# Six of thirteen band loads moved to GpSimd's queue, and the squares of x1 moved to ScalarE, in a local-attention layer

**Profile.** The page is one execution under the profiler, slowest core; times in us unless marked ns, Lnnn a source line. Parts: engine busy times, 40 slices in busy tenths (PEclk is TensorE's granted clock), DMA queues, the critical chain, the costliest instruction groups (busy, mean ns, idle before and its releaser), DMA issues. The chain is left out here.

```text
span 3025.5 us, 157519 instructions
## 1 busy us (share of the span) xinstructions
PE 2683.5 (89%) x64345; PEld 2408.9 (80%) x64345; DVE 2270.3 (75%) x3787; ACT 1501.4 (50%) x2220; POOL 1717.0 (57%) x2324
## 2 busy tenths in 40 slices
PE   7879999898898988988989899888889999859999
PEld 3368888887888887888888788888788888849998
DVE  8967777776777777777777677777677777738888
ACT  4445555554555555555555455555455555513332
POOL 2046776766766766666666677666667777620000
PEclk9979999999999999999999999999999999979999
DMA  6547777777777777777777778777777878738777
GB/s 248 214 136 221 226 230 222 226 216 220 214 223 219 228 222 227 203 223 213 224 215 218 206 220 226 217 217 220 207 222 218 231 223 228 223 97 223 220 220 198
DMA packets 629667, 650.76 MB, mean 215 GB/s; under 512 B 46560, under 2 KB 461220, under 8 KB 625064
## 3 DMA queue, kind: packets, MB, share of 16 engines
q1 hardware_dynamic: 483496, 569.16, 63.6%
q10 hardware_dynamic: 145664, 73.41, 9.8%
HBM read 188.34 MB, written 152.06 MB: 113 GB/s over the span
## 5 line engine op out<-in xcount | busy, mean ns | idle before, releaser
L849 DVE TENSOR_TENSOR v_s<-ps_v,v_s 128x768 f16<-128x768 f32 x768 | 734.2, 956 | 469.7 <-ACT v_s L764 457.6
L764 ACT ACTIVATE v_s<-ps_v 128x768 f16<-128x768 f32 x768 | 622.0, 810 | 864.6 <-PE ps_v L662 854.6
L696 PE MATMUL ps_y<-band,vt 117*64 117x45 f16 (+1 forms) x40960 | 885.0, 205 | 179.9 <-issue 142.4
L696 PEld LDWEIGHTS ps_y<-band,vt 117*64 117x64 f16 x40960 | 816.6, 117 | 261.9 <-issue 208.4
L662 PE MATMUL ps_v<-wv_h,xn 128*128 128x128 f16 x9216 | 929.7, 222 | 45.2 <-issue 26.4
L662 PE MATMUL ps_v<-wv_l,xn 128*128 128x128 f16 x4608 | 834.2, 222 | 9.1 <-issue 9.1
L905 POOL TENSOR_TENSOR an<-e,ri 128x648 f32<-128x648 f32 x256 | 483.4, 1888 | 618.3 <-issue 335.1
L662 PEld LDWEIGHTS ps_v<-wv_h,xn 128*128 128x128 f16 x9216 | 749.6, 99 | 86.2 <-issue 35.7
L662 PEld LDWEIGHTS ps_v<-wv_l,xn 128*128 128x128 f16 x4608 | 458.7, 100 | 29.4 <-issue 8.2
L918 POOL TENSOR_TENSOR a_s<-an,a_s 128x648 f16<-128x648 f32 x256 | 376.3, 1470 | 112.2 <-ACT a_s L797 105.6
L672 PE MATMUL ps_l<-wq_h,xn 128*128 128x324 f16 x1024 | 303.6, 309 | 30.7 <-issue 13.0
(11 more groups left out here) (199 smaller groups left out, 2937.4 us busy)
## 6 DMA issues: line engine op xcount, KB each, us to landing
vt<-v_s SPq DMA_DIRECT2D x1024, 234.0 KB
a_scratch<-a_s SPq DMA_DIRECT2D x128, 648.0 KB, 6.1
vt<-v_s SPq DMA_DIRECT2D x256, 216.0 KB
band<-a_scratch SPq DMA_DIRECT2D x896, 50.6 KB
band<-a_scratch ACTq DMA_DIRECT2D x768, 50.6 KB
xc<-in_x SPq DMA_DIRECT2D x32, 1024.0 KB, 4.8
x_in<-in_x SPq DMA_DIRECT2D x256, 128.0 KB, 4.6
x_scratch<-x_s ACTq DMA_DIRECT2D x256, 128.0 KB, 4.3
```

Source lines behind the costliest of these rows:

```text
L696: last = pe.matmul(o[:, col:col + hi - lo, r:r + 3], vt[0:KT, slot // 2, t, row, 64 * h:64 * h + 64], win[:, h, l, lo:hi, :], start=tile = ...
L764: act.activation(vp[:, :, :, 0, :], ps_v[(u + g) % 2][:, 0:768].rearrange("p (q h d) -> p q h d", q=3, d=HD), ACT.Copy).then_inc(vhi_done, 1)
L849: dve.tensor_tensor(vp[:, :, :, 1, :], ps_v[(u + g) % 2][:, 0:768].rearrange("p (q h d) -> p q h d", q=3, d=HD), vp[:, :, :, 0, :], ALU.su ...
```

**Old kernel.**

- time, median of three: 3,043.47 us (3,041.99 to 3,054.46)
- the profiled execution: 3,027.19 us, span 3,025.5 us
- steps in the main stage: 102 in the 1,000 us from 1,000 to 2,000 us
- busy, 1,500 to 2,000 us: TensorE 447.8 us, VectorE 368.6, ScalarE 265.4, GpSimd 337.6
- granted TensorE clock there: 0.98
- DMA share there: 0.77, 219 GB/s

**Reference program.**

```python
x = x + _L0_conv_ref(_gn(x), w_qkv, w_v, w_proj)      # layer 0
x = x + _L1_conv_ref(_gn(x), gamma, beta, W)          # layer 1, binarized 3x3 convolution
...
# layer 0: every pixel attends, in 4 heads, over the 9 values of its 3x3 patch
att = softmax(einsum('bhwc,oc->bhwo', x, w_qkv).reshape(B, N, 4, 9, 9) * scale)
v   = einsum('pij,bnpj->bnpi', w_v, patches(x))       # one 128x128 matrix per patch position
out = einsum('bhnpq,bhnqd->bhnpd', att, v)
y   = fold(out)                                       # the 9 results are added to their 9 pixels
return einsum('bhwc,oc->bhwo', y, w_proj)
...
def _gn(v):  # needs, per image and group of 4 channels, the mean and the variance, so the sums of x1 and of x1 squared
```

**Change tried.** The six loads with odd index go from ScalarE in the odd step to GpSimd at the end of the even step, with a semaphore of their own. ScalarE squares x1 into a second half of its buffer after it has issued the store of x1, and GpSimd adds both halves to one accumulator with one instruction of 512 columns. The copy of one pair of row ends becomes an addition of zeros.

```diff
# TensorE, ahead of the band matmuls
-                                pe.wait_ge(s_ra[slot // 2], 16 * JT * (it + 1))
+                                pe.wait_ge(s_ra[slot // 2], 16 * (JT + 1) // 2 * (it + 1))
+                                pe.wait_ge(s_rp[slot // 2], 16 * (JT // 2) * (it + 1))
# ScalarE
-                            if u % 2 == 1 and valid(i, u, -2):
-                                after(act, y_done, least(i, s - 4))
-                                load_bands(i, u, slice(0, 4))
...
-                            if u % 2 == 1 and valid(i, u, -2):
-                                load_bands(i, u, slice(4, 6))
...
+                                after(act, stat_done, s - 9)
+                                act.activation(x1_s[:, slot, 1].rearrange("p r c -> p (r c)"),
+                                               x1_s[:, slot, 0].rearrange("p r c -> p (r c)"), ACT.Square).then_inc(sq_done, 1)
# GpSimd
+                        def load_bands(i, u):
+                            slot, it = place(i, u, -1)
+                            half = slot // 2
+                            av = a_d[half].rearrange("(j t) (q c) -> j q t c", j=JT, q=K2)
+                            for j in range(1, JT, 2):
+                                pool.dma_start(band[K2 * j:K2 * (j + 1), half, :, j:j + 3, :].rearrange("q t m c -> q t (m c)"),
+                                               av[j]).then_inc(s_rp[half], 16)
...
-                            if valid(i, u, -7):
-                                pool.tensor_tensor(sq_p, sq_p, x1_sq[:], ALU.add).then_inc(stat_done, 1)
...
+                            if valid(i, u, -7):
+                                pool.wait_ge(sq_done, s - 6)
+                                after(pool, stat_done, s - 7)
+                            if u % 2 == 0 and valid(i, u, -1):
+                                slot, it = place(i, u, -1)
+                                after(pool, y_done, least(i, s - 4))
+                                pool.wait_ge(s_wa[slot // 2], 16 * (it + 1))
+                            if valid(i, u, 2):
                                 pool.wait_ge(xhi_done, s + 3)
                                 pool.tensor_tensor(rows[:, 1, :, TILES:TILES + W], xv, rows[:, 0, :, TILES:TILES + W],
                                                    ALU.subtract).then_inc(xlo_done, 1)
+                            if valid(i, u, -7):
+                                slot, it = place(i, u, -7)
+                                acc_p = acc[:, bass.ds(it // IPI, 1)].rearrange("p a k c -> p (a k c)")
+                                pool.tensor_tensor(acc_p, acc_p, x1_s[:, slot].rearrange("p k r c -> p (k r c)"), ALU.add).then_inc(stat_done, 1)
+                            if valid(i, u, 2):
                                 pool.wait_ge(xlo_done, s + 3)
...
-                                pool.tensor_tensor(x1_sq[:], x1p, x1p, ALU.mult).then_inc(sq_done, 1)
...
-                                pool.tensor_copy(rows[:, :, :, 0:TILES - 1], rows[:, :, :, W + 1:W + TILES]).then_inc(ends_done, 1)
+                                pool.tensor_tensor(rows[:, :, :, 0:TILES - 1], rows[:, :, :, W + 1:W + TILES], zeros[:],
+                                                   ALU.add).then_inc(ends_done, 1)
                                 pool.tensor_copy(rows[:, :, :, W + TILES + 1:XW], rows[:, :, :, TILES:2 * TILES - 1]).then_inc(ends_done, 1)
-                            if valid(i, u, -6):
-                                pool.tensor_tensor(sum_p, sum_p, x1p, ALU.add).then_inc(sq_done, 1)
+                            if u % 2 == 0 and valid(i, u, -1):
+                                load_bands(i, u)
```

More of the change, by code:

```diff
@@ L220, in build_kernel @@
         gn_bias = sb("gn_bias", [P, B], F32)
-        acc_sum = sb("acc_sum", [P, B, 256], F32)
-        acc_sq = sb("acc_sq", [P, B, 256], F32)
+        acc = sb("acc", [P, B, 2, 256], F32)
         wbin = sb("wbin", [P, K2, C], F16)
@@ L238, in build_kernel @@
             spread = sb("spread", [P, JT, TILES], F32, l0)
+            zeros = sb("zeros", [P, 2, 2, TILES - 1], F16, l0)
             carry = sb("carry", [P, 2, 2, 256], F32, l0)
@@ L331, in _ @@
                         pool.memset(carry[:], 0.0).then_inc(s_cst, 1)
-                        pool.memset(acc_sum[:], 0.0).then_inc(s_cst, 1)
-                        pool.memset(acc_sq[:], 0.0).then_inc(s_cst, 1)
+                        pool.memset(zeros[:], 0.0).then_inc(s_cst, 1)
+                        pool.memset(acc[:], 0.0).then_inc(s_cst, 1)
                         pool.memset(band[:, 0].bitcast(U32), 0).then_inc(s_cst, 1)
@@ L507, in build_kernel @@
                 x_keep = sb("x_keep", [P, XR, 4, 2, C], F32, c)
-                x1_s = sb("x1_s", [P, 4, 2, C], F32, c)
-                x1_sq = sb("x1_sq", [P, 256], F32, c)
+                x1_s = sb("x1_s", [P, 4, 2, 2, C], F32, c)
                 xf = sb("xf", [P, 2, W], F32, c)
@@ L528, in build_kernel @@
                 s_ra = [sem(f"band_loaded{k}", c) for k in range(2)]
+                s_rp = [sem(f"band_by_pool{k}", c) for k in range(2)]
                 s_st = [sem(f"x1_stored{k}", c) for k in range(4)]
@@ L747, in _ @@
                     def _(act):
[L748 to L755, removed]
                         def values_hi(i, u, g):
@@ L806, in step @@
                                 act.wait_ge(x1_done, s - 5)
-                                act.dma_start(x1_d[bass.ds(2 * s - 12, 2)].rearrange("r w c -> w r c"), x1_s[:, slot]).then_inc(s_st[slot], 16)
+                                act.dma_start(x1_d[bass.ds(2 * s - 12, 2)].rearrange("r w c -> w r c"), x1_s[:, slot, 0]).then_inc(s_st[slot], 16)
+                                after(act, stat_done, s - 9)
+                                act.activation(x1_s[:, slot, 1].rearrange("p r c -> p (r c)"),
+                                               x1_s[:, slot, 0].rearrange("p r c -> p (r c)"), ACT.Square).then_inc(sq_done, 1)
                         run_steps(act, step)
@@ L869, in step @@
                                 after(dve, stat_done, s - 9)
-                                dve.tensor_tensor(x1_s[:, slot].rearrange("p r c -> p (r c)"), ps_m[:, 0:256],
+                                dve.tensor_tensor(x1_s[:, slot, 0].rearrange("p r c -> p (r c)"), ps_m[:, 0:256],
                                                   x_keep[:, bass.ds(it % XR, 1), slot].rearrange("p a r c -> p (a r c)"), ALU.add).then_inc(x1_done, 1)
@@ L924, in step @@
                                                    ALU.subtract).then_inc(xlo_done, 1)
-                                pool.wait_ge(xlo_done, s + 3)
-                            if valid(i, u, -6):
[L927 to L932, removed]
-                                pool.tensor_tensor(x1_sq[:], x1p, x1p, ALU.mult).then_inc(sq_done, 1)
-                            if valid(i, u, 2):
-                                pool.tensor_copy(rows[:, :, :, 0:TILES - 1], rows[:, :, :, W + 1:W + TILES]).then_inc(ends_done, 1)
+                            if valid(i, u, -7):
[3 more added lines that the diff above has]
+                            if valid(i, u, 2):
+                                pool.wait_ge(xlo_done, s + 3)
+                                pool.tensor_tensor(rows[:, :, :, 0:TILES - 1], rows[:, :, :, W + 1:W + TILES], zeros[:],
+                                                   ALU.add).then_inc(ends_done, 1)
                                 pool.tensor_copy(rows[:, :, :, W + TILES + 1:XW], rows[:, :, :, TILES:2 * TILES - 1]).then_inc(ends_done, 1)
-                            if valid(i, u, -6):
-                                pool.tensor_tensor(sum_p, sum_p, x1p, ALU.add).then_inc(sq_done, 1)
+                            if u % 2 == 0 and valid(i, u, -1):
+                                load_bands(i, u)
                         run_steps(pool, step)
@@ L945, in build_kernel @@
         sign2 = sb("sign2", [P, 2], F32)
-        norm_params(nc, "d", B, NPIX, float(H * W), EPS_GN, [acc_sum[:, :, 0:C], acc_sum[:, :, C:2 * C]],
-                    [acc_sq[:, :, 0:C], acc_sq[:, :, C:2 * C]], ones, group, gn_scale[:], gn_bias[:],
+        norm_params(nc, "d", B, NPIX, float(H * W), EPS_GN, [acc[:, :, 0, 0:C], acc[:, :, 0, C:2 * C]],
+                    [acc[:, :, 1, 0:C], acc[:, :, 1, C:2 * C]], ones, group, gn_scale[:], gn_bias[:],
                     (gam[:], bet[:], EPS_BN, theta[:], sign2[:]))
```

**Forecast.** TensorE was taken to bound the main stage. Losing 1.0 to 1.5 us a pair and winning back 0.5 to 0.9 gave net 0.5, times 128 pairs 64 us slower; the forecast was 3,095 us, 2,980 to 3,220.

**Effect.** The edit cost 3.1% of the run time.

The changed kernel took 3,128.53 us (median of 4 runs, 3,119.1 to 3,134.15) against 3,042.73 us for the kernel before beside it: ratio 1.0307, 95% interval 1.0269 to 1.0345, so about 3.1% slower. The profiled execution has a span of 3,127.2 us.

The account below looks back on a forecast made before the run.

Parts of the forecast that it names:

- Issues by GpSimd of 1 us each, 6 us a pair: End of GpSimd's even step: the six moved band loads were estimated at 1 us an issue, 6 us a pair.
- GpSimd held up makes the row ends late, and the third values group of the even step waits: Odd step's rows come 2 to 4 us late, slack about 1 us; TensorE loses 1.0 to 1.5 us a pair.
- TensorE wins back 0.5 to 0.9 us a pair in band waits: Ahead of the band matmuls: TensorE's 124 us over 107 waits would shrink by 0.5 to 0.9 us a pair.
- GpSimd saves 0.7 us a step by the merged sums: On GpSimd: a square and two sums, 2.09 us a step, give way to one wide addition of about 1.4 us.
- A net of 0.5 us a pair, 64 us: Main stage: TensorE's loss of 1.0 to 1.5 us a pair, less 0.5 to 0.9 won back, times 128 pairs.

**Why the prediction of a slower kernel held, and where its reasons failed.**

The forecast was 3,095 us (2,980 to 3,220), slower; the kernel took 3,128.5 us against 3,042.7, ratio 1.0307. The side and the range held. The reason given was mostly not the reason: that the side came out is in good part luck, and the range was wide, from 2% below the kernel before to 6% above it. The working's own sum, 3,043 and 64 us, gives 3,107; nothing in it explains the forecast's 12 us less.

The largest part of the 3.1% goes with moving six of the thirteen band loads to GpSimd's transfer queue. With the loads alone moved the kernel took 3,104.4 us, ratio 1.0253. With the statistics left out besides, so that GpSimd had less work than before the change and issued the loads as early as ScalarE had, it still took 3,093.0 us, 1.0202, and TensorE waited for almost nothing of GpSimd's computing (0.5 us) but 184 us for bands. The same loads on ScalarE's queue, only counted on a semaphore of their own, gave 1.0074, with 161 us of band waits against 146.5 before. So 0.7% goes with the separate count and 1.3% with the queue and, not parted from it, the moment of issue. The second part is the sums: with the square on ScalarE and one wide sum on GpSimd, and no load moved, the ratio is 1.0100; with GpSimd kept busy besides for about as long as six issues it is 1.0148. So about half of the 3.1% comes without GpSimd's queue, most of it by the sums, which the prediction counted as a gain. The loads alone and the sums alone make 3.5%, so the two overlap in the changed kernel.

- *Issues by GpSimd of 1 us each, 6 us a pair.* Mis-sized: the trace has 0.579 us each, 3.4 us for six. GpSimd's pair was thus far from full. By the Trainium skill, in Perfetto Trace Analysis, section DMA Instruction — SWDGE (GPSIMD), such a span ends when the last descriptor is written and not when data has moved; the trace agrees: 570 ns (median) an issue, and 3.6 us (median) to the landing.
- *GpSimd held up makes the row ends late, and the third values group of the even step waits.* The delay is real: ready at 6.37 us after the fold (VectorE's addition that closes a step's band matmuls) that opens the even step, in place of 4.98, and TensorE's wait for them grew from 11.5 to 50.7 us over 2,100 us. But as the carrier of the whole loss this step failed. With the statistics left out that wait was gone and 2.0% was still lost. With GpSimd kept busy for about as long as six issues, and the loads left with ScalarE, the loss over the sums alone was 0.5% (3,077.1 against 3,062.6 us), 0.11 us a pair in place of the 1.0 to 1.5 that the prediction put there. With the wide sum moved behind the row ends, and so ahead of the issues, that wait fell to 10.0 us and the kernel took 3,138.5 us, no less; but there the loads were also issued 0.7 us later.
- *TensorE wins back 0.5 to 0.9 us a pair in band waits.* Failed, in sign: they grew from 146.5 to 170.1 us, and the longest of those put down to the bands' transfers from 2.9 to 3.9 us. The prediction treated a transfer as the same whoever issues it, and priced only the issue; the wait on a second semaphore it put at nothing.
- *GpSimd saves 0.7 us a step by the merged sums.* In busy time this is right, if a little small: 1.27 us in place of 2.09. On the path it was a loss: 3,062.6 us with this part alone, ratio 1.0100. The sum of squares that was removed had stood in GpSimd's wait for ScalarE (its idle time there rose from 112 to 277 us), and the wider sum stands ahead of the row ends, where the square had been shorter; the wait for them grew from 11.5 to 34.0 us.
- *A net of 0.5 us a pair, 64 us.* The main stage grew by 0.73 us a pair, 93 us. What was not in the sum at all is TensorE's clock: after a wait of 3.48 us it went to 1.2 GHz for 6.8 us, after one of 1.21 us it did not. Over the span the mean fell from 0.970 to 0.955, which by (1 - clock) x span is at most 50 of the 102 us between the two profiled executions. Long waits for bands seem to cost more than as much waiting in short pieces: the run with GpSimd kept busy waited 83.6 us for bands and 130.4 for row ends, none of the latter over 2.0 us, together about as much as the changed kernel's 170.1 and 50.7, and lost 1.5% at a mean clock of 0.969, not 3.1% at 0.955.

How the queue costs this is partly shown. By the packets in the traces a load took the DMA engines 4.4 us on GpSimd's queue in the changed kernel and 3.7 on ScalarE's before, though the bytes are the same (50.6 KB). SyncE's seven band loads share those engines, and their packets of 576 bytes took 50 ns on average in place of 41; they took 45 to 50 ns in every run with six loads on GpSimd's queue, 43.5 with one, and 40 to 42 in every run with none. The Trainium skill, in DMA: Bandwidth & Descriptors, section SWDGE vs HWDGE vs iDMA, says that for GpSimd's transfers a program on GpSimd writes the descriptors, and that each DMA engine takes turns between these and the other queues; the 0.57 us of GpSimd's time an issue and the slower packets of SyncE agree with that. The first packet began 1.45 us (median) after the start of the first issue on GpSimd's queue and 1.2 us after it on ScalarE's, 0.25 us apart. The Trainium skill, in DMA: Bandwidth & Descriptors, section Specifications, gives about 1 us to the first byte for GpSimd's path and 0.6 for the others, which are 0.4 apart; the measured gap is smaller.

Which loads came last depends on the moment of issue. With the loads alone moved, GpSimd's six were all there 23.8 us after the fold that opens the even step and SyncE's seven at 22.4; with the statistics left out and GpSimd's issues about 2 us earlier, at 22.7 and 23.4; with the loads on ScalarE's queue and a count of their own, at 22.8 and 22.3. That the lateness alone sets the cost is not shown: with four of ScalarE's six loads issued 0.9 us later all thirteen had landed at 23.5 us, nearly as late as the 23.7 without statistics, and the kernel lost nothing (1.0015). A run in which GpSimd issues at ScalarE's moments would part the queue from the moment of issue; there is none. The clock goes with part of it: (1 - clock) x time is 130 us in the median without statistics and 108 with the count of their own, so at most 22 of the 40 us between them. Why the split count goes with 0.7% is open too.

**What to carry to other kernels.**

A load moved to another engine's queue is not the same load: price its landing and what it does to the queues beside it, and not only the issue; a loop that already waits for such loads shows it at once (here 2.5% for six loads of 50.6 KB a pair). Before an engine's work is shortened, see which of it stands in a wait and costs nothing, and what stands ahead of the result that others need. Waits of TensorE are not worth their sum: a few long ones can cost the clock besides. And give a second count, or a second wait, its own run before its cost is put down to what moved.

**What the runs showed of the hardware that was not expected.**

- A load was 99 packets on ScalarE's queue, 90 of them of 576 bytes, and 48 on GpSimd's, where nine of 4,608 bytes and nine of 1,152 carry the data. In fewer and larger packets it took more of the engines' time, 4.4 us against 3.7.
- SyncE's 576-byte band packets took 40 to 42 ns on average in every run without loads on GpSimd's queue, 43.5 with one load on it and 45 to 50 with six.
- After 3.48 us without a matmul the granted clock was 0.50 for 6.8 us, though TensorE was busy again in full from 1,196 us on.
- A second semaphore wait ahead of the band matmuls, with nothing moved, went with 0.7% (1.0042 to 1.0106).
- ScalarE's band loads issued 0.9 us later changed nothing that can be measured (1.0015, 0.9987 to 1.0043).
